# The reciprocal root of a layer norm's variance: a logarithm, an exponential and a Newton step, or one power on GpSimd

### What does this kernel compute?

```python
def _layernorm(x, axis=-1, eps=1e-05):
    m = jnp.mean(x, axis=axis, keepdims=True)
    v = jnp.var(x, axis=axis, keepdims=True)
    return (x - m) / jnp.sqrt(v + eps)

x = x + _L0_attn_ref(_layernorm(x, axis=-1), L0_attn_w_in, L0_attn_b_in, L0_attn_a, L0_attn_b, L0_attn_w_out, L0_attn_b_out)
x = x + _L0_xattn_ref(_layernorm(x, axis=-1), ctx_1024, mask_BxS2_ik0, L0_xattn_map_W, L0_xattn_map_b)
x = x + _L0_ffn_ref(_layernorm(x, axis=-1), L0_ffn_w_router, L0_ffn_w_block)
```

### What was edited?

The power (v + eps)^-0.5 is formed on GpSimd from an addition and a power with a tensor of exponents. Ln, Exp and three of the four small VectorE operations are gone, and so are their buffers and semaphores; the shift stays on VectorE. In each step GpSimd does the two new operations ahead of the subtraction of the mean. At the start they come ahead of the cast of the mask.

```diff
@@ GpSimd @@
             nc.gpsimd.memset(decay_row[:], 1.0).then_inc(filled, 1)
+            nc.gpsimd.memset(neg_half[:], -0.5).then_inc(filled, 1)
...
+            def root(s, lag):
+
+                if not columns(s, lag):
+                    return
+                (lo, hi), p = columns(s, lag), s.slot(lag)
+                if s.kk == FIRST:
+                    pool.wait_ge(filled, 6)
+                for signal, behind in ((stats_1, lag - 2), (stats_2, lag), (stats_3, lag + 2)):
+                    if s.has(behind):
+                        pool.wait_ge(signal, s.upto(behind))
+                apart(pool, s)
+                nc.gpsimd.tensor_scalar(spread[:, p, lo:hi], mv[:, p, lo:hi, 1], 1.0, EPS, ALU.mult,
+                                        ALU.add).then_inc(spread_ready, 1)
+                pool.wait_ge(spread_ready, sets(s, lag))
+                if s.has(lag - 1):
+                    reusable(pool, s, lag - 1, xn1_ready)
+                if s.has(lag + 2):
+                    reusable(pool, s, lag + 2, xn3_ready)
+                nc.gpsimd.tensor_tensor(rstd[:, p, lo:hi], spread[:, p, lo:hi], neg_half[:, lo:hi],
+                                        ALU.pow).then_inc(root_done, 1)
...
             def step(s):
                 add_map_b(s, 2)
                 keep(s, 3)
                 sum_column(s, 0)
                 mask_context(s, -1)
+                root(s, 0)
                 centre2(s, 0)
                 norm2(s, 0)
@@ ScalarE @@
-                nc.scalar.activation(log_var[:, p, lo:hi], mv[:, p, lo:hi, 1], ACT.Ln, bias=eps_col[:, 0:1]).then_inc(log_done, 1)
-                act.wait_ge(log_done, sets(s, lag))
-                nc.scalar.activation(guessed[:, p, lo:hi], log_var[:, p, lo:hi], ACT.Exp, scale=-0.5).then_inc(guess_done, 1)
@@ VectorE @@
-                if part == 0:
-                    dve.wait_ge(guess_done, sets(s, lag))
-                    nc.vector.scalar_tensor_tensor(t0, y, -0.5, y, ALU.mult, ALU.mult).then_inc(refined, 1)
-                    return
-                dve.wait_ge(refined, sets(s, lag + 1, 3) + part)
-                if part == 1:
-                    nc.vector.scalar_tensor_tensor(t1, var, EPS, t0, ALU.add, ALU.mult).then_inc(refined, 1)
-                elif part == 2:
-                    nc.vector.scalar_tensor_tensor(r, t1, 1.5, y, ALU.add, ALU.mult).then_inc(refined, 1)
-                else:
-                    nc.vector.scalar_tensor_tensor(n, mean, -1.0, r, ALU.mult, ALU.mult).then_inc(norm_ready, 1)
+                dve.wait_ge(root_done, sets(s, lag))
+                nc.vector.scalar_tensor_tensor(shift[:, p, lo:hi], mv[:, p, lo:hi, 0], -1.0, rstd[:, p, lo:hi], ALU.mult,
+                                               ALU.mult).then_inc(norm_ready, 1)
```

More of the change, by code:

```diff
@@ L113, in decoder_layer @@
         mv = sb("mv", [P, U, 3 * J, 2])
-        log_var = sb("log_var", [P, U, 3 * J])
-        guessed = sb("guessed", [P, U, 3 * J])
-        refining = sb("refining", [P, U, 2, 3 * J])
+        spread = sb("spread", [P, U, 3 * J])
+        neg_half = sb("neg_half", [P, 3 * J])
         rstd = sb("rstd", [P, U, 3 * J])
@@ L174, in decoder_layer @@
         stats_3 = sem("stats_3")
-        log_done = sem("log_done")
-        guess_done = sem("guess_done")
-        refined = sem("refined")
+        spread_ready = sem("spread_ready")
+        root_done = sem("root_done")
         norm_ready = sem("norm_ready")
@@ L393, in _ @@
             nc.gpsimd.tensor_scalar(w_nat[:, 0], w_nat[:, 0], cols[:, 1:2], None, ALU.mult).then_inc(w_in_scaled, 1)
-            pool.wait_ge(mask_loaded, 16)
-            nc.gpsimd.tensor_copy(mask_nat[:], mask_int[:]).then_inc(mask_cast, 1)
+            def root(s, lag):
[17 more added lines that the diff above has]
+                                        ALU.pow).then_inc(root_done, 1)
             def centre2(s, lag):
@@ L461, in start @@
             def start():
+                root(f1, 0)
+                pool.wait_ge(mask_loaded, 16)
+                nc.gpsimd.tensor_copy(mask_nat[:], mask_int[:]).then_inc(mask_cast, 1)
                 mask_context(f2, -1)
+                root(f2, 0)
                 sum_column(f3, 0)
                 mask_context(f3, -1)
+                root(f3, 0)
                 centre2(f3, 0)
@@ L468, in start @@
                 mask_context(f4, -1)
+                root(f4, 0)
                 centre2(f4, 0)
@@ L484, in finish @@
                 sum_column(s1, 0)
+                root(s1, 0)
                 centre2(s1, 0)
@@ L489, in finish @@
                 sum_column(s2, 0)
+                root(s2, 0)
                 centre2(s2, 0)
@@ L493, in finish @@
                 keep(s3, 3)
+                root(s3, 0)
                 add_map_b(s4, 2)
                 keep(s4, 3)
+                root(s4, 0)
                 keep(s5, 3)
@@ L520, in copy_map_W @@
                 nc.scalar.activation(mapWT[:], wide[:, 0, 0:P], ACT.Copy).then_inc(map_copied, 1)
-            def guess(s, lag):
-                if not columns(s, lag):
-                    return
[L527 to L530, removed]
-                nc.scalar.activation(log_var[:, p, lo:hi], mv[:, p, lo:hi, 1], ACT.Ln, bias=eps_col[:, 0:1]).then_inc(log_done, 1)
-                act.wait_ge(log_done, sets(s, lag))
-                nc.scalar.activation(guessed[:, p, lo:hi], log_var[:, p, lo:hi], ACT.Exp, scale=-0.5).then_inc(guess_done, 1)
             def copy_turned(s, lag, turned, dst, rows, width, *used):
@@ L598, in start @@
             def start():
-                guess(f1, 0)
                 norm1(f2, -1)
@@ L602, in start @@
                 copy_turned(f2, -1, xn1_turned, xn1T, P, J * S, h_done)
-                guess(f2, 0)
                 copy_turned(f2, -1, masked_turned, c_maskedT, P, J * Q, mapped_done, scores_done)
@@ L609, in start @@
                 copy_mapped(f3, 0)
-                guess(f3, 0)
                 copy_turned(f3, -1, masked_turned, c_maskedT, P, J * Q, mapped_done, scores_done)
@@ L617, in start @@
                 copy_turned(f4, 1, probs_turned, probsT, Q, J * S, att_done)
-                guess(f4, 0)
                 copy_turned(f4, -1, masked_turned, c_maskedT, P, J * Q, mapped_done, scores_done)
@@ L627, in step @@
                 copy_gate(s, 3)
-                guess(s, 0)
                 copy_turned(s, 1, probs_turned, probsT, Q, J * S, att_done)
@@ L640, in finish @@
                 copy_turned(s1, 1, probs_turned, probsT, Q, J * S, att_done)
-                guess(s1, 0)
                 copy_gate(s1, 3)
@@ L650, in finish @@
                 copy_turned(s2, 1, probs_turned, probsT, Q, J * S, att_done)
-                guess(s2, 0)
                 copy_gate(s2, 3)
@@ L657, in finish @@
                 copy_turned(s3, 1, probs_turned, probsT, Q, J * S, att_done)
-                guess(s3, 0)
                 copy_gate(s3, 3)
@@ L661, in finish @@
                 copy_turned(s4, 3, xn3_turned, xn3T, P, J * S, g_done)
-                guess(s4, 0)
                 copy_gate(s4, 3)
@@ L719, in make_decay, with shifts @@
                 made_then_wait(nc.vector.memset(decay_row[:, :, 0], 0.0))
-            def newton(s, lag, part):
+            def shifts(s, lag):
                 if not columns(s, lag):
@@ L726, in newton @@
                 (lo, hi), p = columns(s, lag), s.slot(lag)
-                mean, var = mv[:, p, lo:hi, 0], mv[:, p, lo:hi, 1]
-                y, r, n = guessed[:, p, lo:hi], rstd[:, p, lo:hi], shift[:, p, lo:hi]
-                t0, t1 = refining[:, p, 0, lo:hi], refining[:, p, 1, lo:hi]
-                if part == 0:
-                    dve.wait_ge(guess_done, sets(s, lag))
-                    nc.vector.scalar_tensor_tensor(t0, y, -0.5, y, ALU.mult, ALU.mult).then_inc(refined, 1)
-                    return
-                dve.wait_ge(refined, sets(s, lag + 1, 3) + part)
-                if part == 1:
-                    nc.vector.scalar_tensor_tensor(t1, var, EPS, t0, ALU.add, ALU.mult).then_inc(refined, 1)
-                elif part == 2:
-                    nc.vector.scalar_tensor_tensor(r, t1, 1.5, y, ALU.add, ALU.mult).then_inc(refined, 1)
-                else:
-                    nc.vector.scalar_tensor_tensor(n, mean, -1.0, r, ALU.mult, ALU.mult).then_inc(norm_ready, 1)
+                dve.wait_ge(root_done, sets(s, lag))
+                nc.vector.scalar_tensor_tensor(shift[:, p, lo:hi], mv[:, p, lo:hi, 0], -1.0, rstd[:, p, lo:hi], ALU.mult,
+                                               ALU.mult).then_inc(norm_ready, 1)
             def scan(s, lag):
@@ L884, in start @@
                 aggregate1(f1, -2)
[L885 to L888, removed]
+                shifts(f1, 0)
                 copy_w_in()
@@ L894, in start @@
                 aggregate1(f2, -2)
[L895 to L898, removed]
+                shifts(f2, 0)
                 scan(f2, -1)
@@ L904, in start @@
                 aggregate2(f3, 0)
```

(11 more changed lines are left out.)

### What does the profiler show before the change?

One profiled execution on the slowest core, in us unless ns is written; L12 is line 12 of the kernel. 1 busy time (PEld: TensorE's weight loads), 2 busy tenths in 40 slices (PEclk: granted clock), 3 DMA queues, 4 the chain that ended last, 5 costly groups with the idle time before them and its releaser, 6 DMA issues. The chain is left out here.

```text
span 224.2 us, 4093 instructions
## 1 busy us (share of the span) xinstructions
PE 157.3 (70%) x1032; PEld 123.3 (55%) x1032; DVE 177.2 (79%) x621; ACT 144.9 (65%) x357; POOL 113.8 (51%) x115
## 2 busy tenths in 40 slices
PE   0468887898988898898988988898885935320000
PEld 0327656677675767677675857676674824220000
DVE  2885869889898989889898989787876376299992
ACT  2543556888869678888879687789656462991000
POOL 5501335757483755757484746657473404498000
PEclk9999999999999999999999999999996695555555
DMA  4842122130303031120303030000000000005576
GB/s 109 196 108 63 52 42 67 25 94 1 91 1 94 4 88 40 55 77 13 91 0 91 0 91 21 22 0 0 0 0 3 0 3 0 0 0 182 156 224 187
DMA packets 25951, 12.84 MB, mean 57 GB/s; under 512 B 1225, under 2 KB 25938, under 8 KB 25938
## 3 DMA queue, kind: packets, MB, share of 16 engines
q1 hardware_dynamic: 25650, 12.62, 20.8%
q10 hardware_dynamic: 288, 0.07, 0.2%
HBM read 8.49 MB, written 4.19 MB: 57 GB/s over the span
## 5 line engine op out<-in xcount | busy, mean ns | idle before, releaser
L575 ACT ACTIVATE xn<-xs,shift,rstd 128x128 f32<-128x128 f32 (+1 forms) x128 | 52.5, 486 | 2.4 <-DVE shift L740 2.3
L773 DVE BATCH_NORM_STATS2 bn<-xs 128x6 f32<-128x128 f32 (+1 forms) x192 | 40.1, 275 | 3.5 <-DMA xs<-in_x 3.3
L404 POOL TENSOR_TENSOR xn<-xs,mv 128x512 f32<-128x512 f32 x16 | 16.7, 1043 | 48.1 <-DVE mv L795 48.1
L1044 PE MATMUL tr<-ident,xn 128*128 128x128 f32 x192 | 30.1, 294 | 5.9 <-ACT xn L575 3.7
L446 POOL TENSOR_TENSOR att<-att,mapb_all 128x512 f32<-128x512 f32 x16 | 20.3, 1270 | 21.3 <-DVE att L766 21.3
L824 DVE SCALAR_TENSOR_TENSOR xs<-att,xs 128x512 f32<-128x512 f32 (+1 forms) x16 | 24.9, 1556 | 6.5 <-POOL att L446 6.5
L1044 PEld LDWEIGHTS tr<-ident,xn 128*128 128x128 f32 x192 | 22.9, 149 | 10.0 <-ACT xn L575 6.7
L553 ACT ACTIVATE probs<-s_ps,negmax 128x120 f32<-128x120 f32 x64 | 17.9, 362 | 15.5 <-DVE negmax L833 15.5
L414 POOL TENSOR_TENSOR xn<-xn,rstd 128x512 f32<-128x512 f32 x16 | 16.7, 1041 | 13.0 <-DVE shift L740 13.0
L1072 PE MATMUL o_ps<-w_outT,yT 128*128 128x128 f32 x128 | 19.1, 295 | 5.6 <-DVE yT L748 5.6
L454 POOL TENSOR_TENSOR kept<-xs,xn 128x512 f32<-128x512 f32 (+1 forms) x16 | 20.4, 1272 | 5.0 <-ACT xn L575 5.0
(11 more groups left out here) (93 smaller groups left out, 308.6 us busy)
## 6 DMA issues: line engine op xcount, KB each, us to landing
xs<-in_x SPq DMA_DIRECT2D x16, 256.0 KB, 3.4
out<-gate SPq DMA_DIRECT2D x8, 512.0 KB, 3.3
c_in<-in_ctx SPq DMA_DIRECT2D x16, 240.0 KB, 3.3
w_nat<-in_L_attn_w_in ACTq DMA_DIRECT2D x1, 64.0 KB, 2.8
w_nat<-in_L_attn_w_out SPq DMA_DIRECT2D x1, 64.0 KB, 3.6
w_nat<-in_L_xattn_map_W SPq DMA_DIRECT2D x1, 64.0 KB, 3.4
mapb_all<-in_L_xattn_map_b SPq DMA_DIRECT2D x1, 64.0 KB, 3.6
block_in<-in_L_ffn_w_block SPq DMA_DIRECT2D x1, 64.0 KB, 2.9
```

What stands on the lines that cost most here:

```text
L575: last = nc.scalar.activation(dst[:, p, j], xs[:, g, j], ACT.Identity, bias=shift[:, p, c:c + 1], scale=rstd[:, p, c:c + 1])
L773: last = nc.vector.bn_stats(bn[:, s.slot(lag), first + j], xs[:, s.group(lag), j])
L1044: last = nc.tensor.transpose(dst[0:cols_, j * rows:(j + 1) * rows], src[0:rows, s.slot(lag), j], ident[0:rows, 0:rows])
```

### How long did it take before?

| | |
|---|---|
| time, median of 3 runs | 226.7 us (225.03 to 227.16) |
| span of the profiled execution | 224.2 us |
| VectorE (DVE) busy | 177.2 us, 79% |
| TensorE (PE) busy | 157.3 us, 70% |
| ScalarE (ACT) busy | 144.9 us, 65% |
| GpSimd (POOL) busy | 113.8 us, 51% |
| a steady step, 110.11 to 120.30 us | 10.19 us: PE 9.12, DVE 9.04, ACT 8.19, POOL 6.18 |
| 150 to 163 us, the steps behind the loop | 13.00 us: PE 11.46, DVE 9.85, ACT 10.87, POOL 7.50 |

### Faster or slower?

New time over old: 1.1288, so slower.

The changed kernel takes 254.95 us (median of 4 runs, 254.22 to 256.6) against 226.31 us of the kernel before (4 runs). The ratio is 1.1288, with a 95% interval of 1.1224 to 1.1353.

What follows compares the result with a forecast made beforehand. VectorE was taken to bound the steady step; a scan 0.3 us later over some 14 steps adds 4.2 us to 226.7, giving 230.9. It predicted 230.5 us, range 223 to 239.

Steps and rivals of the forecast that it cites:

- VectorE sets the pace, and what delays the scan after the statistics delays the step.: Steady step: VectorE is busy 9.04 of 10.19 us; statistics to scan takes 1.79 us before the change.
- The shift meets GpSimd's subtraction and stands still until it ends.: After the power, GpSimd goes straight to its 1.04 us subtraction; the shift, needing a signal first, finishes at 2.1 us.
- The power takes 0.5 us.: GpSimd between statistics and scan: 0.5 us assumed for the power, which ends about 0.98 us after the statistics.
- the pessimistic case: GpSimd's power takes 1 us instead, costing 0.8 us a step and giving 238 us.
- 0.3 us a step, 4.2 us in all, 230.9 us.: Scan starts 0.3 us later than before; over some 14 steps 4.2 us, so 226.7 + 4.2 = 230.9 us.
- The chain: Statistics to scan: GpSimd starts after 0.18 us, add 0.25, power 0.5, then the held shift; scan at 2.05 to 2.1.
- Slower, by the way forecast.: Whole kernel slower by over 1%, chance 0.58, through a later scan behind GpSimd's add and power and the held shift.
- The strongest way to a faster kernel: the scan starts as soon as its product is there, 221.7 us.: Shift gets ahead of GpSimd's subtraction, saving 0.35 us a step: 226.7 - 5 = 221.7 us; chance of over 1% faster 0.2.
- The relief of ScalarE lies beside the path.: ScalarE's 0.5 us saved a step gains nothing as exponentials wait for VectorE; helps a little in the last steps.

### Why was the prediction wrong in size?

The main cause, outright: the power on GpSimd takes 2.28 us for twelve values a partition, and VectorE, which sets the pace, waits for it in every step. With only the power replaced by a multiplication, whose values are other ones, the same kernel took 219.9 us; with it, 254.95. Everything else in the change is a gain: with the multiplication the ratio to the kernel before was 0.974 (0.965 to 0.983).

- *VectorE sets the pace, and what delays the scan after the statistics delays the step.* Right. From statistics to scan a steady step took 3.67 us instead of 1.79, and these stretches make up 25.7 of the 29.2 us by which the last scan was late.
- *The shift meets GpSimd's subtraction and stands still until it ends.* Right. The shift took 1.00 us and ended with the subtraction; with the subtraction held back until the shift was made it took 0.17 us, and the scan started 0.84 us sooner. The Trainium skill, "SBUF — State Buffer", section "SBUF: two separate sides", has the same rule for a VectorE operation with two SBUF inputs beside a GpSimd operation: who starts first holds the shared ports for its whole instruction. For the subtraction the trace agrees (it starts 0.06 us ahead of the shift). For the power it does not: with one of 2.28 us run beside the old Newton operations, these ran at 0.17 us each while it worked, and there the measurement decides.
- *The power takes 0.5 us.* This is the step that failed, a term of the sum that was mis-sized. It was estimated from small copies of GpSimd, 0.19 to 0.67 us, though no row held a power; even the pessimistic case was given only 1 us. It measured 1.02 us for 4 columns, 1.64 for 8 and 2.28 for 12. A multiplication of the same tiles took 0.21, so that the small copies did give the price of a small operation, but not of this one.
- *0.3 us a step, 4.2 us in all, 230.9 us.* Measured were 1.88 us a step. With 2.28 us for the power, the predicted sum comes to 0.3 + 1.78 = 2.08 us a step, and 14 steps give 29 us: 256 us, near the 254.95 measured. That it comes so near is in part luck. The chain had been reckoned 0.2 us a step too long (with the multiplication of 0.21 us the scan started after 1.60 us, so that with a power of 0.5 it would have been 1.89, only 0.1 us later than before), and the steps with a lower clock, worth about 1.9 us in ten, were not in it.
- *Slower, by the way forecast.* The direction came true through the failed term. An estimate from the run with the multiplication, 219.9 us and 0.29 us more for each of the 20 powers, all on the path, is 225.7 us, no slower than the kernel before: had the power cost what was assumed, the forecast of a slower kernel would not have held.
- *The strongest way to a faster kernel: the scan starts as soon as its product is there, 221.7 us.* It did not come about: the product was ready 2.30 us before the scan started. Its sum took 0.35 us a step, where its own times, 111.74 and 111.32 us, give 0.42; 14 steps would be 5.9 us, and 220.8 us.
- *The relief of ScalarE lies beside the path.* In the steady step this holds: with the multiplication, a step fell from 10.19 to about 10.0 us, as the scan's start did (1.60 us after the statistics instead of 1.79). What it is worth in the last steps stays open: behind the last scan the kernel with the multiplication was 3.6 us quicker than the one before, but TensorE's granted clock differed there (0.77 before, 0.91 with the multiplication).
- *What the prediction did not have.* First, the longer wait empties TensorE. In a steady step it sits idle for 2.45 us ahead of the output product, instead of 0.43. In six of ten steady steps the granted clock was then 0.86 to 0.87 on average, between its two levels of 1.2 and 2.4 GHz; in one of them the product's eight matmuls took 1.95 us instead of 1.16, with 0.54 granted. Matmuls put into the gap brought the clock from 0.92 to 1.00 over ten steps and saved 1.9 us there, but cost more elsewhere (262.12 us in all). So this is a small part of the loss. Second, the power also takes time in GpSimd's own list: with the addition and the power run beside the old Newton way and nobody reading their result, the kernel still lost 15.1 us (241.61 us), because GpSimd's additions come later and VectorE's sum then waited 23.2 us in all instead of 6.5. Taking the shift's wait for the power away would therefore bring back only part of the time, here 13.3 of 28.6 us: VectorE then waits for GpSimd further on.

### What carries over to other kernels?

The price of an operation follows from what it computes as well as from its size: a power on GpSimd took about 11 times as long as a multiplication of the same twelve columns, so measure one by itself before it goes into a chain. An engine with half its time free still has a list in fixed order, and 2.6 us more a step in front of what another engine awaits cost 15 us over the kernel even when nobody read the result. Two small operations on ScalarE and three on the busy VectorE were cheaper here than one long one on the half idle GpSimd.

### What did the runs show of the hardware?

- GpSimd's power of fp32 tensors took 1022, 1642 and 2280 ns for 4, 8 and 12 columns on 128 partitions, 157 ns a column and some 0.4 us besides. The multiplication took 202, 206 and 214 ns. A product of 512 columns took 1041 ns, 2 ns a column, so that a column of the power is over 70 times as dear. The Trainium skill, "GPSIMD Engine Reference", section "Elementwise — side-by-side cycle accounting", gives about 2.6 cycles per element to a two-input operation; with the 1.2 GHz that the same section reckons with, this is an estimate of 2.2 ns a column. The products here are near that, the power is not.
- A power that ran did not hold up VectorE's operations with two SBUF inputs (0.17 us each beside a power of 2.28 us), but a subtraction of 512 columns did (0.97 to 1.03 us). Why the two differ was not tried.
- GpSimd started its next operation 0.06 to 0.08 us before VectorE, which it had just released, could start, so that the subtraction ran and the shift waited: in the changed kernel the shift took 996 and 1002 ns on average with 8 and 12 columns, where the subtraction comes behind the power, and 179 ns with 4, where none does.
